# The last softmax stage of a graph network laid out features outside, and groups that signal once

## What was changed

`softmax_flat` takes the place of `softmax_pass` for the last softmax. A chunk has the same 52 columns, gathers and loads; its tiles lie features outside, [feature, column], with 54 columns for each feature: one carried column in front and one closing column behind. The closing column pushes the maximum down by a large number (and zeroes the sums' factor), and the carried column sets the state of the next feature's run, so one scan instruction walks 32 features of 54 columns, 1728 elements. A chunk has two maximum scans and four sum scans, the latter in place in `PV`. The logits in PSUM are written with features outside by four subtractions; a tile `kx` of the additive kill values is filled by ACT; two copies and two memsets on DVE fill the carried and closing columns; the maximum `M`, the addition to the values, the subtraction and the weighing are one instruction a half. ACT copies the sums back to edge order (`DN`) in two copies, and the store of the sums waits for these (`copied`). GpSimd waits for both halves of `valued`.

In the other stages, groups of instructions that each raised a semaphore now raise it once, at the last, and the waits count groups: the one-hots of L321, the one-hots and fill scans of the sort, the scans of `sum_pass`, of the pass over moved rows, of `softmax_pass` (still used for "L1") and of the similarity pass. One of them stands for all here.

```diff
@@ -1223,9 +1226,10 @@
                     for f in range(F):
-                        dve.tensor_tensor_scan(rows[b][:, :, f], k, rows[b][:, :, f], last[:, f:f + 1],
-                                               ALU.mult, ALU.add).then_inc(scanned, 1)
-                    dve.wait_ge(scanned, (ch + 1) * F)
+                        t = dve.tensor_tensor_scan(rows[b][:, :, f], k, rows[b][:, :, f], last[:, f:f + 1],
+                                                   ALU.mult, ALU.add)
+                    t.then_inc(scanned, 1)
+                    dve.wait_ge(scanned, ch + 1)
...
@@ -1606,11 +1612,196 @@
+    @phase
+    def softmax_flat(name, idx_arr, table, side_arr, last, lastmax):
+        NC = NT // TS
+        one = name == "L1"
+        W_ = F if one else 2 * F
+        TB, HB, HF, SL = TS + 2, (TS + 2) * F // 2, F // 2, 4
...
+        with ExitStack() as c, nc.Block() as block:
+            idx = [alloc(c, f"idx{b}", [P, TS], I32) for b in range(2)]
+            rows = [alloc(c, f"rows{b}", [P, TS, W_]) for b in range(2)]
+            side = alloc(c, "side", [P, TS, F])
+            M = alloc(c, "M", [P, TS, F]) if one else keeps.rearrange("p a n -> p (a n)").rearrange("p (t f) -> p t f", f=F)
+            lx_banks = ps(c, "lx", [P, 2, 4 * 512])
+            Hp = alloc(c, "Hp", [P, F * TB + 1])
+            kx = alloc(c, "kx", [P, F, TB])
+            PV = alloc(c, "PV", [P, 2, F, TB])
+            DN = alloc(c, "DN", [P, TS, 2 * F])
+            lx_flat = [lx_banks[:, h, 0:HB] for h in range(2)]
+            lx = [x.rearrange("p (f t) -> p f t", t=TB) for x in lx_flat]
+            kx_flat = kx.rearrange("p f t -> p (f t)")
+            PV_flat = PV.rearrange("p s f t -> p s (f t)")
+            H_before = Hp[:, 0:F * TB].rearrange("p (f t) -> p f t", t=TB)
+            H_upto = Hp[:, 1:F * TB + 1].rearrange("p (f t) -> p f t", t=TB)
+            by_edge = lambda t: t.rearrange("p f t -> p t f")
+            half = lambda h: slice(h * HF, (h + 1) * HF)
+            flat_half = lambda h: slice(h * HB, (h + 1) * HB)
...
+            @block.sync
+            def _(sp):
+                def load_side(i, b):
+                    ch = i * 2 + b
+                    if not isinstance(i, int) or i or b:
+                        sp.wait_ge(formed, ch * 2 if one else ch * SL)
+                    sp.dma_start(side[:, :, :], cols(side_arr, ch, TS)).then_inc(side_in, 16)
+                def load_indices(i, b):
+                    if not isinstance(i, int) or i:
+                        sp.wait_ge(rows_in[b], i * 16 * TS)
+                    sp.dma_start(idx[b][:, :], cols(idx_arr, i * 2 + b, TS)).then_inc(idx_in[b], 16)
+                def step(i, b, last_step=False):
+                    ch = i * 2 + b
+                    load_side(i, b)
+                    if not last_step:
+                        load_indices(*((i, 1) if b == 0 else (i + 1, 0)))
+                    if not isinstance(i, int) or i or b:
+                        store(ch - 1)
+                def store(ch):
+                    sp.wait_ge(maxed, (ch + 1) * 2)
+                    sp.dma_start(cols(maxes, ch, TS), M[:, :, :]).then_inc(mstored, 16)
+                    sp.wait_ge(copied, (ch + 1) * 2)
+                    sp.dma_start(cols(sums2[0:EP, :], ch, TS), DN[:, :, :]).then_inc(sstored, 16)
...
+            @block.gpsimd
+            def _(pool):
+                gathers(pool, table, idx, rows, idx_in, rows_in,
+                        lambda e, i, b: e.wait_ge(valued, (i * 2 + b - 1) * 2), go, TS, NC)
+            @block.scalar
+            def _(act):
+                def kill(ch):
+                    k = neg[:, bass.ds(ch * TS, TS)].unsqueeze(1).to_broadcast([P, F, TS])
+                    act.activation(kx[:, :, 1:TS + 1], k, ACT.Copy).then_inc(kills, 1)
+                def fades(i, b, last_step=False):
+                    ch = i * 2 + b
+                    for h in range(2):
+                        x, p = lx_flat[h], PV[:, 0, half(h), 1:TB]
+                        act.wait_ge(dk, ch * 2 + 1 + h)
+                        act.activation(p, lx[h][:, :, 1:TB], ACT.Relu, scale=-1.0).then_inc(act_step, 1)
+                        act.wait_ge(act_step, ch * 4 + h * 2 + 1)
+                        act.activation(p, p, ACT.Exp, scale=-1.0).then_inc(expd, 1)
+                        act.activation(x, x, ACT.Relu).then_inc(act_step, 1)
+                        act.wait_ge(act_step, ch * 4 + h * 2 + 2)
+                        act.activation(x, x, ACT.Exp, scale=-1.0).then_inc(faded, 1)
+                    if not last_step:
+                        kill(ch + 1)
+                    if not (isinstance(i, int) and i == 0 and b == 0):
+                        act.wait_ge(sstored, ch * 16)
+                    for s_ in range(2):
+                        act.wait_ge(summed, ch * 2 + 2)
+                        act.activation(DN[:, :, s_ * F:(s_ + 1) * F], by_edge(PV[:, s_, :, 1:TS + 1]), ACT.Copy).then_inc(copied, 1)
+                act.wait_ge(begun, 4)
+                kill(0)
...
+            @block.vector
+            def _(dve):
+                dve.memset(Hp[:, 0:1], -2 * BIG).then_inc(begun, 1)
+                dve.memset(kx[:, :, 0:1], 0.0).then_inc(begun, 1)
+                dve.memset(kx[:, :, TS + 1:TB], -2 * BIG).then_inc(begun, 1)
+                dve.memset(PV[:, :, :, :], 0.0).then_inc(begun, 1)
+                dve.memset(H_upto[:, :, TS], -BIG).then_inc(carried, 1)
+                dve.wait_ge(begun, 4)
+                def step(i, b):
+                    ch = i * 2 + b
+                    first = isinstance(i, int) and i == 0 and b == 0
+                    l, v = [by_edge(x[:, :, 1:TS + 1]) for x in lx], val_of(b)
+                    dve.wait_ge(carried, ch * 2 + 1)
+                    if not first:
+                        dve.wait_ge(summed, ch * 2)
+                    for h in range(2):
+                        dve.tensor_copy(lx[h][:, :, 0], H_upto[:, half(h), TS]).then_inc(edged, 1)
+                        dve.memset(lx[h][:, :, TS + 1], -3 * BIG).then_inc(edged, 1)
+                    dve.wait_ge(side_in, ch * 16 + 16)
+                    if one:
+                        for h in range(2):
+                            dve.tensor_copy(l[h], side[:, :, half(h)]).then_inc(formed, 1)
+                        dve.wait_ge(formed, ch * 2 + 2)
+                    else:
+                        dve.wait_ge(rows_in[b], (i + 1) * 16 * TS)
+                        for n in range(SL):
+                            e, h = slice(TS // 2 * (n % 2), TS // 2 * (n % 2 + 1)), n // 2
+                            dve.tensor_tensor(l[h][:, e, :], side[:, e, half(h)], rows[b][:, e, half(h)], ALU.subtract).then_inc(formed, 1)
+                            dve.wait_ge(formed, ch * SL + n + 1)
+                    dve.wait_ge(edged, ch * 4 + 4)
+                    dve.wait_ge(kills, ch + 1)
+                    if not first:
+                        dve.wait_ge(mstored, ch * 16)
+                    for h in range(2):
+                        x = lx_flat[h]
+                        dve.tensor_tensor_scan(Hp[:, h * HB + 1:(h + 1) * HB + 1], x, kx_flat[:, flat_half(h)], Hp[:, 0:1],
+                                               ALU.max, ALU.add).then_inc(seen, 1)
+                        dve.wait_ge(seen, ch * 2 + h + 1)
+                        dve.tensor_tensor(M[:, :, half(h)], by_edge(H_before[:, half(h), 1:TS + 1]), l[h],
+                                          ALU.max).then_inc(maxed, 1)
+                        if not first:
+                            dve.wait_ge(copied, ch * 2)
+                        if one:
+                            dve.wait_ge(rows_in[b], (i + 1) * 16 * TS)
+                        dve.tensor_tensor(by_edge(PV[:, 1, half(h), 1:TS + 1]), v[:, :, half(h)], l[h],
+                                          ALU.add).then_inc(valued, 1)
+                        dve.wait_ge(maxed, ch * 2 + h + 1)
+                        dve.wait_ge(valued, ch * 2 + h + 1)
+                        dve.tensor_tensor(x, x, Hp[:, flat_half(h)], ALU.subtract).then_inc(dk, 1)
+                    for h in range(2):
+                        dve.wait_ge(expd, ch * 2 + 1 + h)
+                        n, p = PV[:, 1, half(h), 1:TB], PV[:, 0, half(h), 1:TB]
+                        dve.tensor_tensor(n, n, p, ALU.mult).then_inc(weighed, 1)
+                        dve.wait_ge(faded, ch * 2 + 1 + h)
+                        dve.wait_ge(weighed, ch * 2 + 1 + h)
+                        if not first:
+                            dve.wait_ge(carried, ch * 2 + 1)
+                        for s_ in range(2):
+                            a = PV_flat[:, s_, flat_half(h)]
+                            t = dve.tensor_tensor_scan(a, lx_flat[h], a, 0.0, ALU.mult, ALU.add)
+                        t.then_inc(summed, 1)
+                    dve.wait_ge(summed, ch * 2 + 2)
```

(87 more changed lines are left out.)

20 lines of the change are left out of this document (11 added, 9 removed).

## The program it belongs to

```python
d = gelu(layer_norm(x @ Wd1 + bd1, g1, b1))
d = gelu(layer_norm(d @ Wd2 + bd2, g2, b2))
logits = w1[target] - w2[source] + d
seg_max = segment_max(logits, target)
e = exp(logits - seg_max[target])
denom = segment_sum(e, target)
a = e / denom[target]
out = segment_sum(a * (w3[source] + d), target)
```

## Where the time went without the edit

| what | us |
|---|---|
| runs shown | 23978.64, 24007.1, 24059.23 |
| median | 24007.1 |
| profiled execution, its own time | 24218.6 |
| its span | 24216.7 |

### Its profile

The page is one execution under the profiler, slowest core; times in us unless marked ns, Lnnn a source line. Parts: engine busy times, 40 slices in busy tenths (PEclk is TensorE's granted clock), DMA queues, the critical chain, the costliest instruction groups (busy, mean ns, idle before and its releaser), DMA issues. The chain is left out here.

```text
span 24216.7 us, 113497 instructions
## 1 busy us (share of the span) xinstructions
PE 4210.8 (17%) x22758; PEld 3202.0 (13%) x22758; DVE 11770.1 (49%) x32045; ACT 3105.3 (13%) x3839; POOL 11836.6 (49%) x12292
## 2 busy tenths in 40 slices
PE   1222224444440111112222211111100000000000
PEld 1111123333330100001111111111100000000000
DVE  4544554444446233333333346666644454566666
ACT  0101111111110111112222211111100000111111
POOL 5444434333332666654444455555465555545444
PEclk7555557666665555555555555555555555555555
DMA  2111111111114111111111122222222221222222
GB/s 60 38 34 39 38 49 44 44 44 44 44 40 204 41 52 49 52 45 43 43 44 40 44 69 83 84 83 85 76 59 55 63 62 54 89 96 98 99 97 83
DMA packets 546330, 1518.63 MB, mean 63 GB/s; under 512 B 263864, under 2 KB 264397, under 8 KB 494082
## 3 DMA queue, kind: packets, MB, share of 16 engines
q1 hardware_dynamic: 151550, 1028.87, 11.1%
q0 software_dynamic: 392160, 467.91, 9.5%
q10 hardware_dynamic: 2068, 16.12, 0.2%
HBM read 714.46 MB, written 803.57 MB: 63 GB/s over the span
## 5 line engine op out<-in xcount | busy, mean ns | idle before, releaser
L923 POOL DMA_INDIRECT rows<-tab,idx x6656 | 6420.4, 965 | 5273.0 <-issue 2073.0
L571 POOL DMA_INDIRECT moved_rows<-recs,sidx x1664 | 1623.4, 976 | 2362.4 <-DVE sidx L685 1863.6
L1226 DVE TENSOR_TENSOR_SCAN rows<-held,last,rows 128x64 f32<-128x64 f32 (+1 forms) x4992 | 1421.4, 337 | 2055.6 <-issue 1902.7
L923 POOL DMA_INDIRECT rows<-in_x,idx x1664 | 1591.8, 957 | 1691.0 <-DMA idx<-src_d 1191.2
L923 POOL DMA_INDIRECT rows<-sums,idx x1664 | 1573.8, 946 | 1580.1 <-DMA idx<-sedge 1080.3
L1609 DVE TENSOR_TENSOR_SCAN DN<-XB,last,VB 128x52 f32<-128x52 f32 x4096 | 1062.1, 313 | 1261.8 <-issue 1261.4
L1609 DVE TENSOR_TENSOR_SCAN DN<-XB,last,PB 128x52 f32<-128x52 f32 x4096 | 957.4, 307 | 555.4 <-issue 432.7
L2029 DVE TENSOR_TENSOR_SCAN own<-keep_p,lastu,own 128x64 f32<-128x64 f32 x1690 | 543.9, 345 | 1198.7 <-issue 1188.3
L654 DVE CUSTOM_DVE_ANT_0 junk<-pV,ohh 128x98 f32<-128x98 f32 x1664 | 425.5, 256 | 1377.2 <-remote 1137.5
L321 DVE TENSOR_TENSOR oh_dl<-dig_dl,held 128x2048 bf16<-128x2048 uint16 (+1 forms) x104 | 237.7, 2286 | 1485.5 <-remote 1143.0
L986 PE MATMUL dist_ps<-dist_w,a3T 65*128 65x512 f32 x416 | 392.8, 1100 | 3259.8 <-ACT a3T L1010 2347.3
(11 more groups left out here) (416 smaller groups left out, 16622.0 us busy)
## 6 DMA issues: line engine op xcount, KB each, us to landing
sums<-DN SPq DMA_DIRECT2D x64, 3328.0 KB
sums<-rows SPq DMA_DIRECT2D x52, 2048.0 KB
rows<-tab,idx POOLq DMA_INDIRECT x6656
maxes<-H SPq DMA_DIRECT2D x64, 1664.0 KB
spread<-zeros SPq DMA_DIRECT2D x52, 1040.0 KB
own<-spread SPq DMA_DIRECT2D x26, 2080.0 KB
dists<-Y SPq DMA_DIRECT2D x104, 512.0 KB
recs<-sums SPq DMA_DIRECT2D x26, 2048.0 KB, 16.2
```

The source lines that it names most:

```text
L571: pool.indirect_dma_start(moved_rows if fill else rec, bass.IndirectOffsetOnAxis(ap=idx[b][:, j:j + 1], axis=0), recs[b][:, j, :], None).t ...
L923: pool.indirect_dma_start(rows[b][:, j, :], None, table, bass.IndirectOffsetOnAxis(ap=idx[b][:, j:j + 1], axis=0)).then_inc(rows_in[b], 16)
L1226: dve.tensor_tensor_scan(rows[b][:, :, f], k, rows[b][:, :, f], last[:, f:f + 1], ALU.mult, ALU.add).then_inc(scanned, 1)
```

## Expected

DVE's short scans beside gathers were taken to pace the last softmax; afterwards POOL's 32 x 69 = 2,208 us plus landing, last chunk, copies and store start the carry 1,150 us earlier: 24007 - 1150 = 22,860 us, range 22,650 to 23,450.

## Timing with the edit

Faster: a run takes 4.8% less time than it did.

| what | us |
|---|---|
| before, median of 4 runs beside it | 24015.47 |
| after, median of 4 runs (22855.69 to 22876.42) | 22872.6 |
| ratio, 95% interval | 0.9522, 0.9505 to 0.9539 |
| profiled execution after, span | 22874.7 |

The change saves 1,143 us; 1,150 were forecast. The profiled execution of before (24218.6) lies at the upper end of that span, so stages of the two profiles are compared one by one, and not their sums.

What follows compares the result with a forecast made beforehand.

Steps and rivals of the forecast that it cites:

- DVE's chunk: DVE's work per chunk of the last softmax after the change: 47 to 59 us, taken as 53.
- The bound from L1577's row: Strided price on DVE, 2.12 ns an element, taken as the upper end for last-softmax logits and maxima.
- the tail: After the last softmax's gathers: 1.6 us landing, 53 last chunk on DVE, 14.5 copies, 10.35 store.
- POOL's chunk: Gathers of a last-softmax chunk with stops beside DVE instructions: 68.5 to 70.8 us, taken as 69.
- 52 gathers at 1.25 are 65.0: Last softmax, per chunk on POOL: 0.95 us a gather plus 0.30 between two, without stops.
- The Trainium skill's inference: Two-input `tensor_tensor` on DVE does not hold up descriptor generation; by it pitch 65.0 and time 22,730 us.
- Groups signal once: Grouped semaphore signals in the other stages: same instructions, same order, costed at nothing.
- the slow rhythm: Rival: signalling once relieves 1.40 us an instruction in other stages; 21,310 us if half goes, 19,770 if all; chance 0.11.
- New waits: Last softmax: waits for ACT's copies, `valued` and index loads stay covered, so POOL does not wait.
- DVE as the bound: Rival, last softmax: DVE, not POOL, bounds afterwards, up to 87 us a chunk, 22,920 to 23,430 us; chance 0.22.
- gathers do not stand still beside the long scans: Denies a rival: long DVE instructions stop last-softmax gathers, 118 us a chunk, 24,425 us; chance 0.05.
- the change does what it says: Denies a rival: something else, such as stores, holds the last softmax, time near 24,000 us; chance 0.02.

Runs made afterwards that it cites:

- half-gather kernel: The changed kernel with 26 of a chunk's 52 gathers left out in the last softmax; 22269.1 us, ratio 0.9180 to before.
- added maxima: The changed kernel with the maximum of each half in the last softmax run two times more; 23045.82 us, ratio 0.9518 to before.
- signals alone: The changed kernel with the last softmax put back to its old form, its scans also signalling once; 24046.92 against 24214.77 us, ratio 0.9935.
- similarity pass with long scans: The changed kernel with the similarity pass also laid out features outside, its 65 + 64 scans a chunk become five; 22662.47 us, ratio 0.9343 to before.
- small stores: The changed kernel with stores of maxima and sums in the last softmax moving one column of 52; 23053.65 us, ratio 0.9504 to before.

## Afterwards

### Why the prediction was right, and where it was not

The forecast of 22,860 us and its case (POOL sets the pace afterwards) held: the time is 22,872.6, DVE waits for rows, and the half-gather kernel shows DVE next. Its mechanism, that six long scans of 22.6 us a chunk take the place of 192 short ones that cost 75 us beside gathers, held as well: they take (473.9 + 244.1) / 32 = 22.4. That the sum met the time so closely is luck, as two terms show:

- **DVE's chunk**, 53 forecast, 47.4 measured. The bound from L1577's row was too high where I had taken it: a strided write into PSUM costs next to nothing here (1.046 us where the contiguous one took 1.033), the maxima and the additions take 3.06 and 3.04 and not 3.53, ACT's copies 6.0 and not 7.3. None of this is on the path, as the 12.2 us of added maxima show; it shortened the tail alone, 71 us where 79.5 stood in the sum.
- **POOL's chunk** was the mis-sized term: 69 forecast as 65.0 plus stops, 71.9 measured. The stops are real (1.70 and 2.67 us in the rows above), but they are not what sets the pace: gathers come at 1.40 us on the mean in the long run, so the step "52 gathers at 1.25 are 65.0" failed, as it read the price from a burst. The 156 gathers in 197 us of the earlier trace rows end before that pace sets in. 32 x 2.9 = 93 us were lost there. The Trainium skill's inference that I had weighed (SBUF — State Buffer, section Who interferes with whom) thus decided nothing in the time. The rows speak against carrying it over to these gathers: beside a weighing with two SBUF inputs a gather took 2.67 us, beside one with an operand in PSUM 0.94. A gather reads its indices from SBUF, too, so the rows don't show which part of it is held.
- **Groups signal once**, costed at nothing, is worth about 100 us outside the last softmax (by itself 157, of which 58 lie in the old form of the last softmax). That the slow rhythm stays was right in the main; that nothing else depends on the signals was not, and what does is not shown. The two errors, 93 less and about 100 more, nearly cancel by luck, which is why the sum came within 13 us.
- **New waits**: none shows. `valued` ends no idle time of POOL and the indices only the first, and the half-gather kernel runs at DVE's own 48 us with `copied` in place.

Of the rivals, DVE as the bound had its room of 16 us (24 measured) against it; the slow rhythm was hardly relieved (1895.8 and 1129.1 us left with the signals alone); gathers do not stand still beside the long scans, as 52 of them in 71.9 us beside 47.4 us of DVE's long instructions show; and the change does what it says.

### What to carry to other kernels

Beside a stream of indirect gathers DVE gets through one short instruction per 1.40 us, after a first burst at full speed (in one chunk of the kernel before, the 30 scans below). There the number of instructions, and not their busy time, prices a stage: a long scan over a layout with carried and closing columns took the place of 32 short ones, and six of them 22.4 us a chunk where 192 short ones had cost 75.

```profile
22046.36 6.95 DVE L1609 TENSOR_TENSOR_SCAN DN<-XB,last,PB 128x52 f32<-128x52 f32 x30 [1.28 <-issue]
```

Then count gathers: the next bound here is 1.40 us for each on the mean, read from a long stretch and not from a burst, and of all that was tried only fewer gathers moved it. When a sum comes out right, the parts should still be run one by one; here two of them were off by about 100 us, in opposite directions.

### What was not expected of the hardware

The first 200 or so gathers of the last softmax go at 1.26 to 1.29 us on the mean and all later ones at 1.38 to 1.40, whether each fetches 64 rows or 128, beside 139 GB/s of traffic or 68; the similarity pass with long scans, whose rows have 65 elements in place of 128, comes to the same pace. Most single gathers still start 1.25 us apart, and with small stores the rows land as soon after a late gather as after an early one. The number is the same as the 1.40 us to which short instructions on DVE slow down, yet memsets of 0.12 us on POOL between the gathers add nothing to a chunk, and with them the pace is there from the start. What the two have in common is not shown here.
